# Expert outputs weighted and summed by accumulating transfers instead of gathered per token

## What was changed

- Each list entry now has the token's number, its routing weight, and the number again as a float. The weights are computed for each chunk before the scatter.
- ScalarE multiplies a block's evicted rows by their weights, one block later.
- Pool adds the scaled rows into one table `acc` of 2048 x 1024 f32 with accumulating indirect transfers; entries of weight 0 get an index out of bounds and are skipped. Two accumulates at once are ruled out by a wait. The table is filled with zeros during attention.
- The store to `ys` and the 32 gathers of the tail go. The tail loads `acc` with 16 plain transfers from SP into 16 buffers.
- VectorE has one addition per tile left beside the statistics; the last addition is on Pool.

```diff
     def ranks(t, c):
         add(t, "rank", c)
+        add(t + 0.01, "pexp", c)
         add(t + 0.06, "rke", c)
...
+    add(10, "zero")
...
-    ys_d = nc.dram_tensor("ys", [NB * B, D], F32)
+    acc_d = nc.dram_tensor("acc", [S, D], F32)
...
-    NX, NG = 11, 6
+    NX = 11
     x1b = [at(f"x1b{i}", [128, D], F32, zb + 57344 + i * 4096 if i < NX else za + (i - NX) * 4096) for i in range(NT)]
     f = za + (NT - NX) * 4096
-    gy = [[at(f"gy{i}_{s}", [128, D], F32, f + (2 * i + s) * 4096) for s in range(2)] for i in range(NG)]
-    f += NG * 8192
+    zt = [at(f"zt{i}", [128, D], F32, f + i * 4096) for i in range(NT)]
+    f += NT * 4096
...
+            elif what == "zero":
+                for tt in range(NT):
+                    e.dma_start(out=acc_d[tt * 128:(tt + 1) * 128, :].rearrange("(p r) d -> p (r d)", p=32),
+                                in_=kaug[96:128, 0:8 * D].bitcast(F32)).then_inc(acz_st, 16)
...
-        for b in range(NB):
-            e.wait_ge(yev_ok, 4 * b + 4)
-            e.dma_start(out=ys_d[b * B:(b + 1) * B, :].rearrange("(p i) d -> p (i d)", i=2), in_=ysb[b % 2][:, :]).then_inc(y_st[b % 2], 16)
         e.wait_ge(y2_mm, NB * NP)
         for tt in range(NX, NT):
             e.dma_start(out=x1b[tt][:, :], in_=x1_d[tt * 128:(tt + 1) * 128, :]).then_inc(x1_in[1], 16)
+        for i in range(2):
+            e.wait_ge(acc_st[i], 32 * ((NB + 1 - i) // 2))
+        for tt in range(NT):
+            e.dma_start(out=zt[tt][:, :], in_=acc_d[tt * 128:(tt + 1) * 128, :]).then_inc(zt_in[tt], 16)
...
+    def pool_acc(e, b, s_last):
+
+        e.wait_ge(ys_ok, 2 * b + 2)
+        e.wait_ge(sx_ok, b + 1)
+        if b >= 1:
+            e.wait_ge(acc_st[1 - b % 2], 32 * ((b + 1) // 2))
+        else:
+            e.wait_ge(acz_st, 16 * NT)
+        for i in range(2):
+            e.indirect_dma_start(
+                out=acc_d[:, :], out_offset=bass.IndirectOffsetOnAxis(ap=sx[:, 2 * b + i:2 * b + i + 1], axis=0),
+                in_=ysb[b % 2][:, i * D:(i + 1) * D], in_offset=None, bounds_check=s_last, oob_is_err=False,
+                compute_op=OP.add).then_inc(acc_st[b % 2], 16)
...
+                if j == 2 and b >= 2:
+                    pool_acc(e, b - 2, s_last)
...
-        e.wait_ge(pos_ok, 1)
-        e.wait_ge(y_st[0], 16 * ((NB + 1) // 2))
-        e.wait_ge(y_st[1], 16 * (NB // 2))
+        pool_acc(e, NB - 2, s_last)
+        pool_acc(e, NB - 1, s_last)
         for tt in range(NT):
-            if tt >= NG:
-                e.wait_ge(out_ok, tt - NG + 1)
-            for s in range(2):
-                e.indirect_dma_start(
-                    out=gy[tt % NG][s][:, :], out_offset=None, in_=ys_d[:, :],
-                    in_offset=bass.IndirectOffsetOnAxis(ap=posi[:, s * NT + tt:s * NT + tt + 1], axis=0)).then_inc(gy_in[tt % NG], 16)
+            e.wait_ge(zn_ok, tt + 1)
+            e.tensor_tensor(x1b[tt][:, :], x1b[tt][:, :], zt[tt][:, :], OP.add).then_inc(out_ok, 1)
...
+        e.wait_ge(pe_ok, c + 1)
+        if c >= 2:
+            e.wait_ge(id_st[c - 2], 128)
+        e.tensor_scalar(pp1[:, :], pd[:, :], 1.0, None, OP.add)
+        for s in range(2):
+            e.tensor_copy(ce[s][:, :, 0], tid[:, 4 * c:4 * c + 4])
+            e.tensor_copy(cf[s][:, :, 2], tid[:, 4 * c:4 * c + 4])
+        e.drain()
+        e.reciprocal(pp1[:, :], pp1[:, :])
+        e.drain()
+        e.tensor_copy(cf[0][:, :, 1], pp1[:, :])
+        e.tensor_tensor(cf[1][:, :, 1], pd[:, :], pp1[:, :], OP.mult)
+        e.drain()
...
+    def dve_sx(e, b):
+
+        e.wait_ge(id_in[b % 2], 16 * (b // 2 + 1))
+        cols = idtf[:, b * 32:(b + 1) * 32].rearrange("p (i w) -> p i w", w=16)
+        f = sxf[:, b % 2 * 2:b % 2 * 2 + 2]
+        e.tensor_scalar(f, cols[:, :, 1], 0.0, float(SKIP), OP.is_equal, OP.mult)
+        e.drain()
+        e.tensor_tensor(sx[:, 2 * b:2 * b + 2], f, cols[:, :, 2], OP.add).then_inc(sx_ok, 1)
...
         for tt in range(NT):
             dve_z(e, tt)
-            if tt >= 1:
-                dve_out(e, tt - 1)
-        dve_out(e, NT - 1)
...
     def dve_z(e, tt):
-        g = gy[tt % NG]
-        e.wait_ge(gy_in[tt % NG], 32 * (tt // NG + 1))
+        z = zt[tt][:, :]
+        e.wait_ge(zt_in[tt], 16)
         e.wait_ge(xin_ok, tt + 1)
-        e.scalar_tensor_tensor(xin[tt % 2][:, :], g[0][:, :], p1[:, tt:tt + 1], xin[tt % 2][:, :], OP.mult, OP.add)
-        e.drain()
-        e.scalar_tensor_tensor(g[0][:, :], g[1][:, :], p2[:, tt:tt + 1], xin[tt % 2][:, :], OP.mult, OP.add).then_inc(z_ok, 1)
-        e.drain()
-        e.bn_stats(fst[:, 12 * tt:12 * tt + 6], g[0][:, 0:512])
-        e.bn_stats(fst[:, 12 * tt + 6:12 * tt + 12], g[0][:, 512:1024])
+        e.tensor_tensor(z, z, xin[tt % 2][:, :], OP.add).then_inc(z_ok, 1)
+        e.drain()
+        e.bn_stats(fst[:, 12 * tt:12 * tt + 6], z[:, 0:512])
+        e.bn_stats(fst[:, 12 * tt + 6:12 * tt + 12], z[:, 512:1024])
...
-    def dve_out(e, tt):
-        e.wait_ge(zn_ok, tt + 1)
-        e.drain()
-        e.tensor_tensor(x1b[tt][:, :], x1b[tt][:, :], gy[tt % NG][0][:, :], OP.add).then_inc(out_ok, 1)
...
+            elif what == "pexp":
+                c = a[0]
+                e.wait_ge(mb_ok, c + 1)
+                e.activation(pd[:, :], pd[:, :], AF.Exp).then_inc(pe_ok, 1)
...
+                if j == 1 and b >= 1:
+                    act_y(e, b - 1)
...
+        act_y(e, NB - 1)
+
+        e.wait_ge(va_ok, 2)
...
+    def act_y(e, b):
+
+        e.wait_ge(id_in[b % 2], 16 * (b // 2 + 1))
+        e.wait_ge(yev_ok, 4 * b + 4)
+        for i in range(2):
+            y = ysb[b % 2][:, i * D:(i + 1) * D]
+            e.activation(y, y, AF.Copy, scale=idtf[:, b * 32 + i * 16 + 1:b * 32 + i * 16 + 2]).then_inc(ys_ok, 1)
```

More of the change, by code:

```diff
@@ L242, in build_nc @@
     cpj = sb("cpj", [128, NP], F32)
-    tid = sb("tid", [128, NT + 15], I32)
+    tid = sb("tid", [128, NT], I32)
     icol = sb("icol", [128, 1], F32)
@@ L260, in build_nc @@
     oh1, oh2, rk = sb("oh1", [128, NT * E], F32), sb("oh2", [128, NT * E], F32), sb("rk", [128, NT * E], F32)
-    p1, p2 = sb("p1", [128, NT], F32), sb("p2", [128, NT], F32)
+    pd, pp1 = sb("pd", [128, 4], F32), sb("pp1", [128, 4], F32)
+    sx, sxf = sb("sx", [128, 2 * NB], I32), sb("sxf", [128, 4], F32)
     xrr, xmr = sb("xrr", [128, NT], F32), sb("xmr", [128, NT], F32)
-    posx, posi = sb("posx", [128, 2 * NT], I32), sb("posi", [128, 2 * NT], I32)
+    posx = sb("posx", [128, 2 * NT], I32)
     widx = sb("widx", [128, NB * NP], I32)
@@ L291, in build_nc @@
     idt = at("idt", [128, NB * 32], I32, zb + 102400)
-    assert zb + 102400 + NB * 128 <= SB_END
+    ent = at("ent", [128, 2 * 8 * 16], I32, zb + 102400 + NB * 128)
+    entf, idtf = ent[:, :].bitcast(F32), idt[:, :].bitcast(F32)
+    assert zb + 102400 + NB * 128 + 1024 <= SB_END
     wsl = [at(f"wsl{j}", [128, WR], BF16, za + j * 2 * WR) for j in range(NP)]
@@ L307, in build_nc @@
                  ("bc8", NB * E), ("ebf", NB), ("oeb", NB * E), ("obb", NB * E), ("bb", NB), ("ib", NB),
-                 ("kk", NB), ("skp", NB), ("sb", NB), ("wr", NB), ("wif", NB * NP), ("b2f", NB), ("b1f", NB), ("dd", NT), ("va", NT),
-                 ("pp", NT * E), ("pq", NT * E), ("pg", 2 * NT)):
+                 ("kk", NB), ("skp", NB), ("sb", NB), ("wr", NB), ("wif", NB * NP), ("b2f", NB), ("b1f", NB), ("va", NT)):
         sm[n] = at(n, [128, w], F32, r)
@@ L336, in build_nc @@
     idz_st, x1_st, wbf_st = sem("idz_st"), [sem("x10_st"), sem("x11_st")], [sem(f"wbf{i}_st") for i in range(E)]
-    t2_st, id_st, id_in = [sem("t20_st"), sem("t21_st")], sem("id_st"), [sem("id0_in"), sem("id1_in")]
+    t2_st, id_st, id_in = [sem("t20_st"), sem("t21_st")], [sem(f"id{i}_st") for i in range(C)], [sem("id0_in"), sem("id1_in")]
     lnvar, lninv, t1_ok, t1T_mm, t1f_ok = sem("lnvar"), sem("lninv"), sem("t1_ok"), sem("t1T_mm"), sem("t1f_ok")
@@ L345, in build_nc @@
     qe_ok, gt_mm, gl_ok, mb_ok, rk_mm, rke_ok, px_ok = [sem("qe0_ok"), sem("qe1_ok")], sem("gt_mm"), sem("gl_ok"), sem("mb_ok"), sem("rk_mm"), sem("rke_ok"), sem("px_ok")
-    xid_ok, idx_ok, dd_ok, de_ok, va_ok, xr_ok, pos_ok = sem("xid_ok"), sem("idx_ok"), sem("dd_ok"), sem("de_ok"), sem("va_ok"), sem("xr_ok"), sem("pos_ok")
+    xid_ok, idx_ok, va_ok, xr_ok, pe_ok = sem("xid_ok"), sem("idx_ok"), sem("va_ok"), sem("xr_ok"), sem("pe_ok")
+    sx_ok, ys_ok, acz_st, acc_st = sem("sx_ok"), sem("ys_ok"), sem("acz_st"), [sem("acc0_st"), sem("acc1_st")]
     b1_in, b2_in, b1a_ok = sem("b1_in"), sem("b2_in"), sem("b1a_ok")
@@ L350, in build_nc @@
     xT_mm, xfa_ok, xfb_ok = sem("xT_mm"), sem("xfa_ok"), sem("xfb_ok")
-    glu_mm, lin_mm, su_ok, h_ok, y2_mm, yev_ok, y_st = sem("glu_mm"), sem("lin_mm"), sem("su_ok"), sem("h_ok"), sem("y2_mm"), sem("yev_ok"), [sem("y0_st"), sem("y1_st")]
-    x1_in, gy_in = [sem(f"x1{i}_in") for i in range(2)], [sem(f"gy{i}_in") for i in range(NG)]
```

(50 more changed lines are left out.)

## What the kernel has to compute

```python
def _moe(t, gate_w, gate_b, mlp1_w, mlp1_b, mlp2_w, mlp2_b):   # t: 2048 x 1024 per core
    logits = t @ gate_w + gate_b                 # E = 8 experts
    top_v, top_i = jax.lax.top_k(logits, K)      # K = 2
    probs = jax.nn.softmax(top_v, axis=-1)
    w = zeros((T, E)).at[arange(T)[:, None], top_i].set(probs)
    for each expert e:                           # hidden size 2048
        h = _swiglu(t @ w1[e] + b1[e])
        y = h @ w2[e] + b2[e]
        acc = acc + w[:, e][:, None] * y
    return acc
# x is 8 x 2048 x 1024
x = x + _layernorm(attention(_layernorm(x)))     # 16 heads, windows of 512 and the one before
x = x + _layernorm(ffn(_layernorm(x)))           # ffn(x) = x + moe(rmsnorm(x))
```

## The kernel as it stood

| | before |
|---|---|
| median of 3 runs | 2226.37 us (2214.95 to 2238.51) |
| profiled execution, its own time | 2207.23 us |
| its span, slowest core | 2205.7 us (cores 2148.2 to 2205.7) |
| granted TensorE clock, mean of that core | 0.894 |
| busy, share of the span | PE 77%, DVE 49%, ACT 29%, POOL 17% |
| DMA packets | 317.99 MB, 144 GB/s on average |
| PE waits for weight pieces (`wsl`) in the page's groups | 94.1 us |

### Its profile

How to read it: one execution, slowest core, us unless ns; L and a number is a source line. 1 busy time by engine, 2 the same in 40 slices (tenths; PEclk the granted TensorE clock), 3 DMA queues, 4 the chain that set the end, 5 groups by cost and what they waited for, 6 DMA issues and landing times.

```text
span 2205.7 us, 33101 instructions; the slowest of 8 cores (2148.2 to 2205.7 us)
## 1 busy us (share of the span) xinstructions
PE 1697.6 (77%) x11026; PEld 1054.8 (48%) x11184; DVE 1074.7 (49%) x1922; ACT 647.6 (29%) x1343; POOL 384.4 (17%) x408
## 2 busy tenths in 40 slices
PE   0677788778887887627882879999999999999800
PEld 0233234323432333325562657777777777777600
DVE  6444666566555654423331334444444444444478
ACT  0144454445444545302110111111111111111144
POOL 2000000020002000131220222223222322322041
PEclk9898998799889987858996989999999999999955
DMA  9999999949994996969797979441951135110195
GB/s 177 149 114 124 131 128 149 132 74 127 139 120 71 129 141 159 202 203 119 139 245 105 266 145 341 172 127 60 346 190 40 51 144 155 50 39 20 40 310 193
DMA packets 91875, 317.99 MB, mean 144 GB/s; under 512 B 26976, under 2 KB 34368, under 8 KB 80448
## 3 DMA queue, kind: packets, MB, share of 16 engines
q0 software_dynamic: 71808, 231.27, 58.8%
q1 hardware_dynamic: 19904, 84.59, 11.4%
HBM read 574.89 MB, written 147.06 MB: 327 GB/s over the span
## 4 chain that ended last, share of the span: by engine, by line
PE 58%; DVE 11%; DVEq 7%; issue 7%; DMA 7%; another core or an unknown queue 5%; ACT 3%; ACTq 1%; POOL 1%; POOLq 0%; SPq 0%
PE psT L1260 13%; PE psO L1260 12%; PE psP L1273 6%; PE psS L1273 6%; DMA wsl<-wbf,widx 5%; DVE mxv L628 3%; PE psP L1084 3%; PE psS L1162 3%; PE psT L1183 3%; PE psO L1202 2%; PE psP L1096 2%; PE psS L1163 2%; PE psS L1165 2%; PE psP L1134 2%
## 5 line engine op out<-in xcount | busy, mean ns | idle before, releaser
L1260 PE MATMUL psT<-xfm,wsl 128*128 128x256 bf16 x2944 | 361.8, 277 | 96.8 <-DMA wsl<-wbf,widx 94.1
L862 DVE TENSOR_SCALAR tl<-psO,b1all 128x256 f32<-128x256 f32 x368 | 161.2, 480 | 547.0 <-PE psO L1260 463.4
L1015 ACT ACTIVATE su<-psT,b1all 128x256 f32<-128x256 f32 x368 | 154.5, 471 | 831.3 <-PE psT L1260 738.4
L1260 PEld LDWEIGHTS psT<-xfm,wsl 128*128 128x128 bf16 x2944 | 290.8, 99 | 170.6 <-issue 100.6
L1260 PE MATMUL psO<-xfm,wsl 128*128 128x256 bf16 x2944 | 356.4, 274 | 1.5 <-issue 1.3
L628 DVE TENSOR_REDUCE mxv<-psS 128x1 f32<-128x768 f32 (+7 forms) x256 | 228.2, 891 | 263.8 <-PE psS L1165 254.6
L984 ACT ACTIVATE attnT<-psT 128x512 bf16<-128x512 f32 x448 | 221.0, 506 | 334.7 <-PE psT L1186 144.3
L1260 PEld LDWEIGHTS psO<-xfm,wsl 128*128 128x128 bf16 x2944 | 290.0, 99 | 38.9 <-issue 2.9
L545 POOL DMA_INDIRECT wsl<-wbf,widx x176 | 175.2, 995 | 712.0 <-PE psP L1273 652.2
L1273 PE MATMUL psP<-wsl,hb 128*128 128x512 bf16 x735 | 218.7, 379 | 0.1
L1273 PE MATMUL psS<-wsl,hb 128*128 128x512 bf16 x644 | 199.0, 379 | 10.3 <-DVE hb L868 5.5
(11 more groups left out here) (194 smaller groups left out, 1713.7 us busy)
## 6 DMA issues: line engine op xcount, KB each, us to landing
wbf<-wpk POOLq DMA_DIRECT2D x32, 3072.0 KB, 152.4
ys<-ysb SPq DMA_DIRECT2D x23, 1024.0 KB
wsl<-wbf SPq DMA_DIRECT2D x8, 1536.0 KB, 10.2
xln<-x SPq DMA_DIRECT2D x16, 512.0 KB, 14.2
xre<-x SPq DMA_DIRECT2D x16, 512.0 KB, 15.0
x<-xre SPq DMA_DIRECT2D x16, 512.0 KB, 12.8
x1b<-x SPq DMA_DIRECT2D x16, 512.0 KB, 8.2
y<-x1b SPq DMA_DIRECT2D x16, 512.0 KB, 3.8
```

What stands on the lines that cost most here:

```text
L862: e.tensor_scalar(l[:, hc * B:(hc + 1) * B], psL[sl][:, hc * B:(hc + 1) * B], b1all[:, c:c + 1], LIMIT, OP.add, OP.min)
L1015: a = e.activation(su[n % 2][:, hc * B:(hc + 1) * B], psG[sl][:, hc * B:(hc + 1) * B], AF.Silu, bias=b1all[:, c:c + 1], scale=ALPHA)
L1260: mm = e.matmul(ps[sl][:, hc * B:(hc + 1) * B], wsl[j][:, off + kc * 256 + hc * 128:off + kc * 256 + (hc + 1) * 128], xfm[b % 2][:, kc * B ...
```

## Expected

TensorE, in the first part weight pieces, was taken to hold the expert stage, with VectorE pacing the tail. 38 us off the tail less 8 us of costs gave net 30 off: 2195 us, 8 times in 10 between 2165 and 2232.

## Timing with the edit

Change in run time: +0.71%.

| | before | after |
|---|---|---|
| median of 20 runs | 2218.66 us (2199.7 to 2370.03) | 2229.53 us (2217.75 to 2400.05) |
| ratio after to before, 95% interval | | 1.0071 (1.004 to 1.0102) |
| profiled execution, slowest core | 2205.7 us | 2218.9 us |
| first expert matmuls, mean over the 8 cores | 983.6 us | 1022.4 us |
| from there to the end of the last eviction, mean | 1089.3 us | 1095.0 us |

A forecast was written before the change was run, and what follows sets the result against it.

The forecast's parts named there:

- The fill in front of the row copies: Attention: small row copies that scores wait for queue behind the table's zero fill, costing up to 10 us.
- Slack of the DMA engines absorbs most of the fill: Attention: slack should absorb most of the 8.4 MB written to zero the table, although the DMA share is 1.01.
- 38 us off the tail: After the last matmul: the tail ends at 2168 us in place of 2205.7, 38 us less.
- The part ahead of the first combination: Tail, before its 16 tiles: two scalings, two issues, a short accumulate and a plain load, about 13 us against 17.
- Pool's addition: End of the tail: the last addition, moved to Pool, taken as 2.5 us with no row pricing it.
- VectorE's period: Tail: VectorE loses two passes per tile and keeps about 3.5 us of 6.1, so 16 tiles take some 56 us.
- 1 to 2 us for the routing weights: Routing: the exponential and the entries at its end add 1 to 2 us.
- ScalarE's scalings fit in its idle time: Expert stage: ScalarE's scalings of the evicted rows fit in its idle time.
- 0 to 10 us for accumulates on the queue of the weight pieces: Expert stage: accumulates share the weight pieces' queue and read their destination too, costing 0 to 10 us where pieces are late.
- The strongest way to the other side: Expert stage: slow accumulates delay weights 3 to 4 us in some 20 blocks; with fill over 75 us, 2265 us.
- 8 more for all of the first two: Attention, routing and expert stage: fill, routing entries and accumulates counted together as 8 us of added time.

## Review

### Why the prediction was wrong

The main cause first: the change sends the 16 zeroing stores, 8.4 MB, in one go from SP, and the 2 KB copies that the score matmuls need are behind them on the same queue. TensorE waits for them for 30 to 38 us on every core, once, near 306 us, and the other engines stand still with it. The stores alone in the kernel before made it 1.9% slower, with the same stall. The changed kernel with these stores spread over the schedule, or at the same point but from ScalarE, has no stall and takes 0.992 and 0.993 of the time before, in place of 1.007. The measured 2229.53 us lie inside the forecast range of 2165 to 2232 us, but only just, and that is luck: the forecast summed to a gain of 30 us, and the stall happened to be about as large as what the tail gave.

Point by point:

- **The fill in front of the row copies, priced at up to 10 us.** This is the step that failed. The mechanism was named, and its size was wrong by three times: the stall was 31 us on the slowest core, 33 us in the mean. The 10 us were not worked out from rows. They could have been: shortly after the stage of the fill the profile before has the DMA share at 1.01 and 152 GB/s for all transfers of the core. 8.4 MB at that rate are 55 us if the fill has all of it, while a pair of row copies is issued every 21 to 27 us there. The first store was issued at 261 us, so this estimate has the queue full until 316 at the earliest, and TensorE, as the trace after shows, needed the copies at 306: some 10 us are the least that the fill costs, and not the most. It shared the rate with the transfers of other queues and was through at 328, 67 us after its first issue. The stall follows from the time until the queue is empty (62.6 us for a load of x behind the fill, 14.9 before), not from how much idle time the DMA engines have later.
- **Slack of the DMA engines absorbs most of the fill.** Right for the bytes: with the fill spread out the first expert matmuls came 3.9 us later than before, in the mean over the cores, and some 1.4 of these belong to the routing. But slack in throughput says nothing of the order within a queue.
- **38 us off the tail.** It was 30.4 us. The part ahead of the first combination was right, 12.6 us against 13 predicted. Pool's addition, estimated at 2.5 us, took 2.35. What failed is VectorE's period: 3.5 us predicted, 3.92 measured, nearly 7 us over 16 tiles, because VectorE's addition of two tiles in SBUF grew from 1.23 to 1.8 us beside Pool's. With Pool's addition cut to one column it took 1.23 us again, the period was 3.3 to 3.4 us as predicted, and the tail fell by 9.7 us. With the last addition back on VectorE the tail was only 5.2 us longer, at 4.4 us a tile. The Trainium skill says in "SBUF — State Buffer", section "SBUF: two separate sides", that a VectorE instruction with two SBUF inputs and a Pool instruction that reads SBUF lock each other out for a whole instruction. By that rule, the trace agrees: all 14 additions of VectorE that began beside one of Pool's, 0.26 to 1.25 us before its end, ended 1.08 or 1.09 us behind it, however early they had begun. That is a little less than the 1.23 us of an undisturbed one, and what makes the difference is not shown.
- **1 to 2 us for the routing weights.** From the last store of x to the first expert matmuls it took 44.7 us before and 46.1 after on the slowest core, 1.4 more: right.
- **ScalarE's scalings fit in its idle time.** Right: TensorE's waits for the products that ScalarE and VectorE make in the expert stage were 3.7 us after and 6.3 us before on the slowest core.
- **0 to 10 us for accumulates on the queue of the weight pieces.** The expert stage grew by 5.7 us in the mean, all of it waits for weight pieces (83.2 us before, 88.9 after). With plain writes in place of the accumulates it took 1090 us on six cores against 1096, but of the two kernels without any accumulate the one before has 1095 there and the one with the zeroing stores alone 1090. The other two cores varied by up to 54 us between kernels, one of them by 26 us when nothing but the zeroing stores was added. So the size fits, a cost of the accumulates is possible and not shown, and what lengthens the two cores stays open.
- **The strongest way to the other side**, slow accumulates that delay weights in each of 20 blocks for 2265 us, did not happen. The kernel became slower by a single wait in attention.

Summed with the measured sizes, in means over the cores: 38.8 us more up to the expert stage, 5.7 in it, and 30.4 off the tail are 14 us more. The prediction had 8 more for all of the first two and 38 off.

### What to carry to other kernels

A large transfer that nobody waits for can cost next to nothing by its bytes (under 4 us here for 8.4 MB, spread out) and still stop the whole core by its place in a queue (33 us here). Look for the smallest transfer that shares the queue and has a consumer, and compare its slack with the large one's size over the bandwidth that the profile shows there, which is the least time that the queue is blocked; then cut the large one into pieces, or issue it from an engine whose queue holds nothing urgent. When an elementwise operation goes to Pool, count what it adds to VectorE's instructions with two SBUF operands at that time.

### What the runs showed of the hardware

- Two transfer queues were served side by side even with the DMA engines full. With 8.4 MB on ScalarE's queue and a DMA share of 1.04 to 1.12, TensorE never waited for copies of 2 KB on SP's queue; behind the same 8.4 MB on SP's own queue they came some 30 us late. The Trainium skill, "DMA: Bandwidth & Descriptors", section "Queues, rings and completion order", says that a DMA engine takes turns between the queues that have work, a packet at a time. That fits both runs.
- An f32 addition of two 128x1024 tiles took 2.35 us on Pool and 1.23 us on VectorE, and one on VectorE that began beside Pool's ended 1.08 us after it, whether it had begun 0.26 or 1.25 us before Pool's end.
- An accumulating indirect transfer of 128 rows kept Pool for 1.59 us, and the same transfer without accumulation for 1.01 us. TensorE's waits for weight pieces, which share the queue with these transfers, were 88.9 us in the mean over the cores after and 83.2 us before.
